# Long convolution and FFN on one core: the first sequences' products in unsplit fp32, the bias b2 added with the residual, and new queue orders

### Which function is being tuned?

```python
q, k, v = (u @ W.T + b for W, b in ((Wq, bq), (Wk, bk), (Wv, bv)))   # then transposed to (b, e, l)
q = dwconv(q, convq_w, convq_b)            # three causal taps per channel
k = dwconv(k, convk_w, convk_b)
kv = k * v
y = irfft(rfft(kv, n=512) * rfft(ssm_kernel, n=512))[..., :256]
y = (y + kv * D_skip) * q
x = layernorm(u + y.transpose @ Wo.T + bo)
# FFN: capacity factor 0.5 on rows of twice the length, so that every row is taken
h = gelu(x @ w1 + b1)                      # 256 -> 1024
processed = h @ w2 + b2                    # 1024 -> 256
x = layernorm(x + x + processed * sigmoid(x @ router_weight + router_bias))
```

### What does the change do?

- The projections and the two transforms of sequences 0 and 1, and attention out and FFN up of sequence 0, are single fp32 products of the tiles as they are; ScalarE, VectorE and GpSimd make no hi and lo of these tiles. The two filter transforms are fp32 as well. `u_f` is now a pair of buffers.
- b2 is no product any more: it is loaded as rows on all partitions, and VectorE adds gate * b2 to x1 (`bias_x1`, two instructions a sequence) before the residual is formed.
- The tiles and steps that made the selecting tile and the split b2 are gone; the weights are still split, but in other places of the queues, and part of this work is later.
- The queues of all five engines have a new order, the DMA queue's too: w1 is now issued behind the load of u for sequence 3.

```diff
+FULL_QKV, FULL_TRANSFORM, FULL_ATT, FULL_HID = 2, 2, 1, 1
...
-                after(sp, u_hi_done, s)
-                after(sp, u_lo_done, s)
-                sp.dma_start(u_f[:, :, :], uT[s]).then_inc(ld_u, 16)
+                if 0 <= s - 2 < FULL_QKV:
+                    for m in range(3):
+                        sp.wait_ge(qkv_ready[m], s - 1)
+                elif s - 2 >= FULL_QKV:
+                    sp.wait_ge(u_hi_done, s - 1 - FULL_QKV)
...
+            for i in range(-3, 9):
+                if i == -2:
                     sp.dma_start(skip[:, :], drow).then_inc(ld_ssm, 16)
                     sp.dma_start(ssm[:, :, :], ssmT).then_inc(ld_ssm, 16)
+                at(i + 3, load_u)
+                if i == -2:
+                    sp.dma_start(tables[:, :], tables_in).then_inc(ld_tab, 16)
+                at(i - 2, store)
                 if i == -1:
+                    sp.dma_start(bo[:, 0, :], bo_in).then_inc(ld_bo, 16)
+                if i == -2:
+                    sp.dma_start(w2_f[:, :], w2).then_inc(ld_w2, 16)
+                    sp.dma_start(wo_f[:, :], woT).then_inc(ld_wo, 16)
+                if i == 0:
+                    sp.dma_start(w1_f[:, :], w1).then_inc(ld_w1, 16)
+                if i == -2:
+                    sp.dma_start(b2_rows[:, :], bass.broadcast_tensor_aps(b2, b2_rows[:, :])[0]).then_inc(ld_b2, 16)
+                at(i + 2, load_x)
+                if i == -3:
+                    sp.dma_start(wqkv_f[:, 0, :], wqkvT[:, 0, :]).then_inc(ld_wqkv[0], 16)
+                if i == 0:
                     sp.dma_start(rw[:, :], rw_in).then_inc(ld_rw, 16)
+                if i == -3:
+                    sp.dma_start(cols[:, :], cols_in).then_inc(ld_cols, 16)
                     sp.dma_start(wqkv_f[:, 1, :], wqkvT[:, 1, :]).then_inc(ld_wqkv[1], 16)
                     sp.dma_start(wqkv_f[:, 2, :], wqkvT[:, 2, :]).then_inc(ld_wqkv[2], 16)
...
+                if s < FULL_QKV:
+                    pe.wait_ge(ld_u[s % 2], 16 * (s // 2 + 1))
+                    pe.wait_ge(ld_wqkv[m], 16)
+                else:
+                    pe.wait_ge(u_hi_done, s + 1 - FULL_QKV)
+                    if s == FULL_QKV:
+                        pe.wait_ge(wqkv_hi_done[m], 1)
+                        pe.wait_ge(wqkv_lo_done[m], 1)
                 for e in range(KD):
                     es = [slice(k * D + e * P, k * D + (e + 1) * P) for k in range(KD)]
-                    last = product((KPS, VPS, QPS)[m][:, e, :],
-                                   [(wqkv_hi[:, m, es[k]], wqkv_lo[:, m, es[k]], u_hi[s % 2][:, k, :],
-                                     u_lo[s % 2][:, k, :]) for k in range(KD)],
-                                   late=late if e == 0 else None, late_a=s == 0)
+                    out_ap = (KPS, VPS, QPS)[m][:, e, :]
+                    if s < FULL_QKV:
+                        for k in range(KD):
+                            last = pe.matmul(out_ap, wqkv_f[:, m, es[k]], u_f[s % 2][:, k, :],
+                                             start=k == 0, stop=k == KD - 1)
+                    else:
+                        last = product(out_ap, [(wqkv_hi[:, m, es[k]], wqkv_lo[:, m, es[k]], u_hi[s % 2][:, k, :],
+                                                 u_lo[s % 2][:, k, :]) for k in range(KD)],
...
-                    last = product(FILT[b][:, n, :],
-                                   [(*tab(n), ssm_hi[:, b * D:(b + 1) * D], ssm_lo[:, b * D:(b + 1) * D])])
+                    last = pe.matmul(FILT[b][:, n, :], tables[:, n * P:(n + 1) * P], ssm[:, b, :], start=True, stop=True)
...
+                    if s < FULL_TRANSFORM:
+                        last = pe.matmul(X[:, n, :, 0, :], tables[:, n * P:(n + 1) * P], kvT_f[:, :, :],
+                                         start=True, stop=True)
+                    else:
+                        last = product(X[:, n, :, 0, :], [(*tab(n), kvT_hi[:, :, :], kvT_lo[:, :, :])],
+                                       late=(kvT_lo_done, s + 1 - FULL_TRANSFORM) if n == 0 else None)
+                    last.then_inc(X_ready[n], 1)
 
...
+                if s < FULL_TRANSFORM:
+                    for n in range(2):
+                        pe.wait_ge(z_ready[n], s + 1)
+                        last = pe.matmul(Y[:, :, :], tables[:, (2 + n) * P:(3 + n) * P], z[:, n, 0:NT, :],
+                                         start=n == 0, stop=n == 1)
+                    last.then_inc(y_ready, 1)
+                    return
...
+                if s < FULL_ATT:
+                    pe.wait_ge(ld_wo, 16)
+                    pe.wait_ge(y2_ready, s + 1)
+                    for t in range(NT):
+                        for e in range(KD):
+                            last = pe.matmul(ATT[:, t, :], y2[:, e, t * P:(t + 1) * P], wo_f[:, e * D:(e + 1) * D],
+                                             start=e == 0, stop=e == KD - 1)
+                    last.then_inc(att_ready, 1)
...
+            def hidden_full(g):
+                for j in range(2):
+                    for k in range(KD):
+                        f = k * DFF + (2 * g + j) * P
+                        last = pe.matmul(HID[g][:, j, :], w1_f[:, f:f + P], x1T_f[:, k, :], start=k == 0, stop=k == KD - 1)
+                last.then_inc(hid_ready[g], 1)
...
-                    pe.matmul(FFN[t][:, 0, :], sel[:, :], b2_hi[:, :], start=False, stop=True).then_inc(ffn_ready[t], 1)
-
-            pe.wait_ge(ones_set, 2)
-            keep_warm(Y, 8)
-            for i in range(-3, 9):
+                    last.then_inc(ffn_ready[t], 1)
...
+            pe.wait_ge(zeroed, 1)
+            keep_warm(Y, 7)
+            for i in range(-2, 9):
+                at(i - 1, down_hi, 1, 2)
+                at(i - 1, down_lo, 1, 1)
+                at(i + 2, project, 0)
+                at(i - 1, down_hi, 0, 1)
+                at(i - 1, down_lo, 1, 2)
+                at(i - 1, down_hi, 1, 3)
+                at(i - 1, down_hi, 0, 2)
+                at(i + 2, project, 1)
+                at(i, transpose_x1)
+                at(i + 2, project, 2)
+                at(i - 1, down_lo, 1, 3)
+                at(i - 1, down_lo, 0, 1)
+                at(i - 1, down_hi, 0, 3)
                 at(i - 1, down_lo, 0, 2)
                 at(i, ffn_up_first)
                 at(i + 1, inverse)
                 at(i, ffn_up, 2)
+                if i == -2:
+                    filters(0)
                 at(i + 1, transpose_y)
                 at(i - 1, down_lo, 0, 3)
                 at(i, ffn_up, 3)
                 at(i + 2, transpose_kv)
+                at(i, down_hi, 1, 0)
                 at(i + 1, attention_out)
                 at(i, down_hi, 0, 0)
                 at(i, down_hi, 1, 1)
+                if i == -2:
+                    filters(1)
                 at(i + 2, forward)
                 at(i, down_lo, 1, 0)
                 at(i, down_lo, 0, 0)
...
+            def bias_x1(s):
+
+                if s == 0:
+                    dve.wait_ge(ld_b2, 16)
+                dve.wait_ge(gate_ready, s + 1)
+                dve.wait_ge(x1T_ready, s + 1)
+                for t in range(NT):
+                    tile = x1[s % 2][:, t, :]
+                    dve.scalar_tensor_tensor(out=tile, in0=b2_rows[:, :], scalar=gate[:, t:t + 1], in1=tile,
+                                             op0=ALU.mult, op1=ALU.add).then_inc(x1_biased, 1)
+
             def residual2(s, t):
-                dve.wait_ge(gate_ready, s + 1)
+                dve.wait_ge(x1_biased, 2 * s + t + 1)
                 after(dve, stored[s % 2], 16 * (s // 2))
...
             def split_z(s, n):
+                if s < FULL_TRANSFORM:
...
+            for i in range(0, 12):
+                if i == 3:
+                    rest_w1(3)
+                at(i - 2, split_x1T)
+                at(i - 1, add_share, 0)
+                at(i - 3, bias_x1)
+                at(i - 1, add_share, 1)
+                at(i - 3, residual2, 1)
+                at(i - 1, split_z, 0)
+                if i == 11:
+                    tail_norm(0)
                 if i == 10:
                     tail_stats(1)
                 if i == 0:
+                    add_skip()
+                    rest_wqkv(1)
+                at(i - 1, split_z, 1)
+                at(i - 1, conv, 1)
+                at(i, conv, 0)
+                if i == 2:
+                    rest_w1(2)
+                at(i, make_kv)
+                at(i - 1, gate_y)
+                if i == 1:
+                    rest(tab_hi_done, tab_lo[:, :], tables[:, 0:4 * P], tab_hi[:, :], tab_lo_done)
+                    rest_wqkv(2)
+                at(i - 2, route)
+                at(i - 1, split_y2)
+                if i == 2:
+                    rest_w1(1)
+                at(i - 3, residual2, 0)
+                at(i - 2, split_h, 1)
+                if i == 0:
+                    rest_wqkv(0)
+                if i == 10:
+                    tail_stats(0)
```

(166 more changed lines are left out.)

239 lines of the change are left out of this document (54 added, 185 removed).

### What did one profiled run look like?

The page is one execution under the profiler, slowest core; times in us unless marked ns, Lnnn a source line. Parts: engine busy times, 40 slices in busy tenths (PEclk is TensorE's granted clock), DMA queues, the critical chain, the costliest instruction groups (busy, mean ns, idle before and its releaser), DMA issues. The chain is left out here.

```text
span 201.7 us, 4099 instructions
## 1 busy us (share of the span) xinstructions
PE 182.3 (90%) x1388; PEld 174.5 (87%) x1388; DVE 166.0 (82%) x359; ACT 138.6 (69%) x306; POOL 63.7 (32%) x90
## 2 busy tenths in 40 slices
PE   6778646699899999999999999999999999999990
PEld 6576526598899999999999999999999999899980
DVE  2588997899998969997999799979999799875243
ACT  5647557368765588768976887778874895883860
POOL 1055032601270029202650246013900271232432
PEclk9969996999999999999999999999999999999997
DMA  6967011100030000050004000400021001001002
GB/s 192 328 253 261 0 36 42 54 2 3 0 104 3 0 0 5 0 156 5 0 2 157 3 0 5 141 15 5 0 67 37 3 2 52 3 0 43 14 0 104
DMA packets 7130, 10.56 MB, mean 52 GB/s; under 512 B 707, under 2 KB 5062, under 8 KB 6854
## 3 DMA queue, kind: packets, MB, share of 16 engines
q1 hardware_dynamic: 7110, 10.31, 15.8%
HBM read 8.21 MB, written 2.10 MB: 51 GB/s over the span
## 5 line engine op out<-in xcount | busy, mean ns | idle before, releaser
L958 POOL TENSOR_TENSOR h_lo<-h_f,h_hi 128x512 fp32r<-128x512 f32 x16 | 20.8, 1300 | 97.4 <-ACT h_hi L566 97.4
L430 PE MATMUL bank<-w_hi,h_hi 128*128 128x256 f32 x128 | 32.1, 282 | 0.0
L431 PE MATMUL bank<-w_lo,h_hi 128*128 128x256 f32 x128 | 32.1, 281 | 0.0
L692 DVE SCALAR_TENSOR_TENSOR acc<-pad,cols,acc 128x256 f32<-128x256 f32 x64 | 28.7, 509 | 0.0
L430 PEld LDWEIGHTS bank<-w_hi,h_hi 128*128 128x128 f32 x128 | 24.1, 188 | 0.0
L431 PEld LDWEIGHTS bank<-w_lo,h_hi 128*128 128x128 f32 x128 | 24.1, 188 | 0.0
L438 PE MATMUL bank<-w_hi,h_lo 128*128 128x256 f32 x128 | 23.4, 286 | 0.0
L718 DVE TENSOR_TENSOR M<-spectrum,H 128x1024 f32<-128x1024 f32 x16 | 19.3, 1209 | 0.0
L438 PEld LDWEIGHTS bank<-w_hi,h_lo 128*128 128x128 f32 x128 | 18.8, 189 | 0.5
L509 ACT ACTIVATE acc<-pad,cols 128x256 f32<-128x256 f32 x32 | 17.3, 591 | 0.0
L498 ACT ACTIVATE pad<-bank,cols 128x256 f32<-128x256 f32 x32 | 13.4, 470 | 5.7 <-PE bank L265 4.2
(11 more groups left out here) (153 smaller groups left out, 578.3 us busy)
## 6 DMA issues: line engine op xcount, KB each, us to landing
u_f<-uT_in SPq DMA_DIRECT2D x8, 256.0 KB, 2.7
w_f<-w_in SPq DMA_DIRECT2D x2, 1024.0 KB, 6.6
x_fa<-u_in SPq DMA_DIRECT2D x4, 256.0 KB, 3.1
x_fb<-u_in SPq DMA_DIRECT2D x4, 256.0 KB, 3.4
out<-r2a SPq DMA_DIRECT2D x4, 256.0 KB, 2.1
wqkv_f<-wqkvT_in SPq DMA_DIRECT2D x3, 256.0 KB, 5.1
out<-r2b SPq DMA_DIRECT2D x3, 256.0 KB, 2.1
tables<-tables_in SPq DMA_DIRECT2D x1, 320.0 KB, 5.6
```

Of the source, the lines that this page charges most:

```text
L430: pe.matmul(FFN[t][:, 0, :], h_hi[:, f, ts], w2_hi[:, fs], start=f == 0, stop=False)
L431: last = pe.matmul(FFN[t][:, 0, :], h_hi[:, f, ts], w2_lo[:, fs], start=False, stop=False)
L692: dve.scalar_tensor_tensor(out=a, in0=pad[:, m, e, tap:tap + L], scalar=cols[:, wcol:wcol + 1], in1=a, op0=ALU.mult, op1=ALU.add).then_inc ...
L958: pool.tensor_tensor(h_lo[:, 2 * g:2 * g + 2, :], h_f[:, POOL_PAIRS.index(g), :, :], h_hi[:, 2 * g:2 * g + 2, :], ALU.subtract).then_inc(h ...
```

### How long did it take before?

| | before |
|---|---|
| median of 3 runs | 201.78 us (201.32 to 202.1) |
| profiled execution: its own time / its span | 203.45 us / 201.7 us |
| TensorE (PE) busy | 182.3 us, 90% |
| weight loads (PEld), beside PE | 174.5 us, 87% |
| VectorE (DVE) busy | 166.0 us, 82% |
| ScalarE (ACT) busy | 138.6 us, 69% |
| GpSimd (POOL) busy | 63.7 us, 32% |
| mean granted TensorE clock | 0.977 |

### Faster or slower?

The edit saved 2.4% of the run time.

| | before | after |
|---|---|---|
| median of 4 runs | 201.9 us (201.32 to 202.1) | 196.94 us (196.39 to 197.56) |
| profiled execution: its own time / its span | 203.45 / 201.7 us | 196.39 / 194.6 us |
| PE busy | 182.3 us, 90% | 183.1 us, 94% |
| DVE busy | 166.0 us, 82% | 166.0 us, 85% |
| mean granted TensorE clock of the profiled execution | 0.977 | 0.992 |

The kernel is faster: the ratio to before is 0.9761, with a 95% interval of 0.9723 to 0.9798. The median fell by 5.0 us, the span of the two profiled executions by 7.1 us.

The account below looks back on a forecast made before the run. Bound by sequence 0's chain, with VectorE full, until its FFN up at 43.52 us, then by full TensorE. 201.8 - 5 (earlier start) + 2 (fp32) - 1.9 (bias products) + 0.7 (waits) = 197.6 us; predicted 197.5, range 194.5 to 202.

Parts of the forecast that it names:

- the pipeline fills 5 us sooner: Before FFN up of sequence 0: about eight passes, some 5.5 us, leave VectorE's way; that FFN starts 5 us earlier.
- an fp32 product of 256 columns costs 0.46 us at full clock: TensorE's price in the first sequences: 0.46 us against 0.36 us for three split products, +0.1 us for each of 24.
- later work nets +0.8 us: Behind the first FFN's start: +2 us for FFN up and one inverse in fp32, -1.9 us bias products, +0.7 us waits.
- The term for new waits: Behind the first FFN's start: 0.7 us added for new waits.
- b2 gives 1.9 us: On TensorE: the sixteen bias products at 0.12 us go, -1.9 us.
- late split tiles eat the gain: VectorE's bias passes make split tiles 0.7 us late in eight sequences; with dearer fp32, 204 us; chance of slower 0.13.

### Why was the prediction right, with two terms mis-sized?

**The outcome.** Forecast were 197.5 us (194.5 to 202) and a faster kernel; measured were 196.94 us against 201.9 us. The direction, the size and the mechanism held. Two terms were off in opposite directions, so that the sum came out nearer than its terms; that part is luck. GpSimd's effect on VectorE was not in the forecast at all.

**The main cause.** While the pipeline fills, VectorE's queue sets when TensorE gets its tiles: in before, from 18.23 to 34.26 us, VectorE was busy for 15.91 of 16.03 us and TensorE for 9.92. The change takes the splits of the first sequences out of that queue and places what is left (splits of weights, the gating of y) behind the conv steps and kv that TensorE waits for. Shown by putting the load back: eleven idle passes (7.5 us) at the places of the removed splits, with all fp32 products kept, made the changed kernel 7.7 us slower (5.7 to 9.7 us), 204.7 us, and moved the start of the first FFN from 34.36 to 40.38 us. That the passes' time and the loss are so close is in part luck: the shift also put VectorE's conv steps beside GpSimd, which cost them 2.0 us more. With the load put back the first FFN still started 3.1 us sooner than in before; the step of ScalarE that z no longer waits for (1.5 us), the weights' splits put off, and the chosen execution of before are what is left for that, and their shares stay open. The fp32 products with the old queue orders reach 199.9 us, 1.8 us less than before; the new orders give the other 3.0 us. Within the orders, two moves in VectorE's queue alone (kv of sequence 1 ahead of the gating of y, one split of w1 later) brought 199.9 to 198.3 us, on another chip and with intervals that touch; TensorE's wait for that kv fell from 3.17 to 1.97 us, and the clock behind it no longer dropped. About 1 us more comes from a pass of GpSimd that no longer runs beside eight conv steps (3.25 us in place of 4.26 us). How the rest of the orders' gain divides among the queues was not tried.

**The step "the pipeline fills 5 us sooner".** The reading was right: VectorE busy for 5.00 of 5 us and TensorE for 2.48 where the change acts. The size was too small. In the profiled executions the first FFN started 9.2 us earlier. At most 2.1 us of that belongs to the choice of executions, since the spans differ by 7.1 us and the medians by 5.0 us. Counted were about eight passes of 0.68 us taken away or put off. The traces show twelve fewer ahead of that FFN: eight splits of tiles removed, and four of the nine splits of weights put behind it. Not counted was the new order of what is left: with the fp32 products and the bias change but the old queue orders, the first FFN started at 39.07 us, and the kernel took 3.0 us more than with the new orders.

**The step "an fp32 product of 256 columns costs 0.46 us at full clock".** It was an assumption, that the first idle matmuls (3.39 us for eight of 128 columns) ran at half speed; worked out from them it gives 0.42 us for 256 columns, a little under the 0.46 us taken. Measured was 0.43 us a product (1.73 us for four), where three split ones have a pitch of 0.36 us. For 128 columns it was 0.24 us when the same idle matmuls were put in a gap 8.81 us into the kernel before. The price was right; the reason was not shown, as the granted clock is recorded as 1.00 over the first idle matmuls as well. The Trainium skill ("FP8 and Floating Point Precision", TensorE Precision Notes) says that true fp32 takes four passes through the array; the ratio of 0.43 to 0.12 us, 3.6, comes near it. TensorE had gaps for the price: its busy time rose by 0.8 us over the whole span, although before had counted some 3.3 us of slow pitches in its own.

**The step "later work nets +0.8 us".** It was +2 us for fp32, -1.9 us for b2, +0.7 us for new waits. Measured was +2.0 us from the first FFN's start to the last matmul. The fp32 products there cost less, some 1.1 us in FFN up (16 x 0.07 us) and 0.3 us or so in one inverse transform. The term for new waits was too small: TensorE stood idle for 2.7 us of this stretch and not for 1.0 us as in before, and 1.99 us of it was one wait for kv of sequence 2. With the 1.9 us of the bias products taken off, these come to +1.2 us; the other 0.8 us is in TensorE's busy time and stays open. The wait has a cause that the prediction did not have: GpSimd's passes run beside VectorE's conv steps. With two of them moved away the eight steps fell from 6.28 to 4.26 us, the wait went and the kernel took 194.2 us.

**The step "b2 gives 1.9 us".** Alone, with nothing else changed, it gave 0.6 us (ratio 0.997, 0.9938 to 1.0001): the load left TensorE, but VectorE had 118.0 in place of 112.7 us of work between 50 and 175 us, and TensorE stood idle 0.75 us longer there, with a new wait of 0.80 us for VectorE's second residual. In the changed kernel TensorE is busy for 124.45 of those 125 us, so there the products' load is likely saved in full; that was argued from the busy time and not run.

**The rival "late split tiles eat the gain".** It ended at 204 us by the bias passes on VectorE, with split tiles that come 0.7 us late in each of eight sequences. In the full stretch of the changed kernel TensorE stayed at 25.00 of 25 us with VectorE at 23.31; only one sequence had a long wait. The rival was right on the kind of cost and wrong on its repetition.

**The clock.** In before the granted clock falls to half after two of the waits (0.50 from 12 to 14 us, behind a wait of 1.89 us, and again behind one of 2.74 us), and the slow pitches add up to some 3.3 us. Filling the gaps with idle matmuls raised the mean granted clock of the executions from about 0.97 to 0.987 and more. That agrees with the Trainium skill ("TensorE: Matmul & The Clock Gate", What's actually happening), where activity releases the throttle. By the medians it gave only 0.7 us (ratio 0.9967, 0.9936 to 0.9998). That a faster TensorE then waits for the same VectorE is the likely reason and is not shown: in the two traces the first FFN started 3.0 us sooner with the gaps filled, but they are of an execution of before 1.7 us above its median and one of the other kernel 0.5 us below its own.

### What carries over to other kernels?

While a pipeline fills, find the engine that is not idle where the other ones wait, and count its passes in the order of its queue, and not only the load of the engine that bounds the full stretch: here eight passes put back ahead of the first FFN moved its start by 6.0 us, some 2 us of it through GpSimd. A product that costs TensorE 20% more (0.43 against 0.36 us) but needs no split of its operands can pay there, where TensorE has gaps; in the full stretch, where it has none, it was not tried. A trace is one execution: two of them differed by 3.0 us where the medians differed by 0.7 us. Before a step of VectorE is moved, look at what GpSimd does beside it: two of its passes in the wrong place cost 1.8 us.

### What did the runs show of the hardware?

VectorE's steps with two SBUF inputs and GpSimd's passes with two SBUF inputs do not overlap freely. Of the eight conv steps of the changed kernel that met three GpSimd passes, five took 475 ns, as alone, and three about 1490 ns (at 39.83, 41.25 and 42.66 us):

```profile
L741 DVE SCALAR_TENSOR_TENSOR acc<-pad,cols,acc x8: 474/475/1492, 37.9 to 42.7; 128x256 f32<-128x256 f32 x8
```

(minimum, median and maximum in ns.) The eight took 3.03 us longer in all than eight alone: the cost is not a slower rate, but steps held back by 1.0 us, one for each GpSimd pass, which itself takes 1.4 to 1.6 us, where one alone takes 1.3 us. The Trainium skill ("SBUF — State Buffer", SBUF: two separate sides) states that the shared pair of ports is an exclusive lock, taken also by a VectorE operation with two SBUF inputs against a GpSimd operation that reads SBUF; by that rule the one that comes second blocks, and the trace agrees, with 3.25, 4.26 and 6.28 us for the same eight steps beside none, one and three passes. This was not expected: the prediction had no term for GpSimd.
